# A convolution-and-attention layer on eight cores: warming products in TensorE's idle stretches of two stages, and bias copies moved to the start of the attention stage

## The chip, the cores and the metric

The kernel runs on all eight cores of one Trainium2 chip. A core has TensorE (PE in the rows, PEld its weight loads), VectorE (DVE), ScalarE (ACT), GpSimd (POOL) and SyncE (SP, which only issues DMAs here). The metric is the device time of the slowest core, in microseconds. No core waits for another one.

## The reference

The input is `x` of shape (2, 128, 64, 64): two images of 4096 tokens with 128 channels. Everything is computed in f32.

```python
x = x + conv(gn(x))                  # layer 0, on channels-last tokens
  # conv: y = ln(x)*g1 + be1; qkv = y @ qkv_w.T + qkv_b
  #       7x7 neighbourhood attention, 4 heads of 32, with a bias table; @ proj_w.T + proj_b
  #       x1 = ln(y)*g2 + be2 @ w1.T + bl1 + x
  #       u  = relu(ln(x1)*g3 + be3 @ w2.T + bl2)
  #       out = ln(u)*g4 + be4 @ w3.T + bl3 + x1
t = tokens(x)
n = ln(t)                            # layer 1, linear attention over the 4096 tokens
q, k = elu(n @ Wq.T + bq) + 1, elu(n @ Wk.T + bk) + 1; v = n @ Wv.T + bv
t = t + (q @ cumsum(k v)) / (q . cumsum(k) + 1e-6)
n = ln(t)                            # 8 experts of 128x128, the best 2 of each token
t = t + sum(gate_e * (n @ expert_w[e] + expert_b[e]))
```

## The kernel before, in words

Four cores share an image. Each of them computes the whole first layer of its image (all 8 bands of 512 tokens, `NBLK`); in the end each turns out its own two bands (`OWN`). The program is four stages, each an `nc.Block()` in which every engine runs a list of its own; semaphores order them, and at a block's end all engines meet before any starts the next block.

1. The first stage (lines 378 to 852) loads x, makes the group norm, the first layer norm, the keys and the values, and writes the values to DRAM (`vtok`, line 370) from where they are loaded in windows (line 312). It also prepares the constants. Three of the additive biases are kept as rows in `bias3`: each f32 row is split into a bf16 part, a second bf16 part of what is left, and the rest (`bhi[:, 0]`, `bhi[:, 1]`, `bres[:, 1]`). ScalarE's `split_biases` makes the parts in steps 2 and 5 and copies them into `bias3` in step 6 (two copies, line 605) and step 7 (one, line 608), by `SPLIT_AT`. The last thing on TensorE is `warm(TR[0])`.
2. The attention stage (lines 856 to 1181) walks over 64 pairs of head and strip group. TensorE makes scores (line 1097), turns the weights (line 1111) and weighs the values (line 1126); VectorE adds the table, ScalarE takes the exponential (line 1044), GpSimd divides (line 936). `project` and `project_w1` of earlier bands lie between. `project` starts with `bias(bank, "p")`, the first reader of `bias3`.
3. The layer stage (lines 1198 to 1405) is a pipeline of periods k = 1 to 10. In period k the bands e = k, f = k-1, c = k-2 and d = k-3 are at different steps. TensorE's list of a period is: `make_z2(e)` (line 255), turn `tn(c)` into the bank `TN_K`, turn `xn(e+1)` into the bank `XN`, the key bias and keys, turn u, (in k = 2 `project_w1` of the last band), the sums (line 1368), `values2`, `make_z3` (line 185). `tn(c)` is written half by VectorE (line 1316) and half by ScalarE (line 1294). Periods 1 and 2 carry the left-over work of the last two bands (`RESIDUAL`). The list ends with `warm(XN)`.
4. The last stage (lines 1408 to 1832) makes the linear attention, the gates and the experts of the core's two bands. VectorE's first instruction copies the core's keys out (line 1562, `dve_taken`), and TensorE's list begins by waiting for it and turning them (line 1733). At line 1809 stand the four warming products of the stage (`warm(G[2], 4)`).

`warm(bank, n)` (lines 188 to 192) issues n products of the identity with itself, 128 by 512, into a bank that nobody reads. One such f32 product stands in the trace as two MATMUL records.

Of the kernel before, what the change touches and what calls it, by code (L numbers as in the profile page):

```python
# [20 lines left out]
P = 128  # L21
# [48 lines left out]
def build(nc, x, xt, kept, prep, rows, rpb, laT, expw, rw, rb, expb, own, out):  # L70
    ctx = ExitStack()
    with ctx:
# [6 lines left out]
        def sem(name):  # L79
            return ctx.enter_context(nc.semaphore(name))  # L80
# [44 lines left out]
        rs = {k: sb(ctx, f"rs{k}", [P, NBLK, T]) for k in NORMS}  # L125
        nb = {k: sb(ctx, f"nb{k}", [P, NBLK, T]) for k in (3, 5)}
        attn_stored = sem("attn_stored")
        per = {}
        for name, n in dict(p_made=1, z1_made=1, x1_ready=T, x1b_ready=1,
                            xn_ready=T, xn_turned=1, xnT_ready=1, z2_made=1, uT_ready=1, u_turned=1, z3_made=1,  # L130
# [63 lines left out]
        def project(pe, bank, m):  # L194

            pe.wait_ge(attn_stored, m + 1)
            wait(pe, q_ready, min(m + 3, NBLK))
            done(pe, "x1_ready", m - 1)
            bias(bank, "p")
            inc(linear(bank, att[:, m], WP), "p_made")  # L200
# [90 lines left out]
        Q = sb(attn_mem, "Q", [P, 2, 2 * STRIPS, NQ])  # L291
        tab = sb(attn_mem, "tab", [P, 2, 3, HEADS, NK])
        V = sb(attn_mem, "V", [CHK, NCH, STRIPS, P])
        v_in = [sem(f"v_in{s}") for s in range(STRIPS)]
        v_out = [sem(f"v_out{i}") for i in range(VBUFS)]

# [81 lines left out]
        with ExitStack() as mem:  # L378
# [20 lines left out]
            bpc = sb(mem, "bpc", [P, 1])  # L399
            XPARTS = 4  # L400

            SPLIT_AT, REST_AT = {2: 0, 5: 1, 6: 2, 7: 3}, {5: 0, 7: 1}
            brow = sb(mem, "brow", [1, len(BIAS), P])
            bhi = sb(mem, "bhi", [1, 2, len(BIAS), P], BF16)
            bres = sb(mem, "bres", [1, 2, len(BIAS), P])
            stat = sb(mem, "stat", [P, NBLK, 6])
            mv = sb(mem, "mv", [P, 2])
            mom = sb(mem, "mom", [P, 2])
# [34 lines left out]
            gn_stats, gn_steps, gn_mom, gn_avg = (sem(n) for n in ("gn_stats", "gn_steps", "gn_mom", "gn_avg"))  # L443
            gn_var, gn_rstd, gn_done = (sem(n) for n in ("gn_var", "gn_rstd", "gn_done"))

            w_scaled, prep_made, w_copied, cols_done, rows_done, split_done = (
                sem(n) for n in ("w_scaled", "prep_made", "w_copied", "cols_done", "rows_done", "split_done"))
            wide_set, wide_turned, wide_ready, r_turned = (
                sem(n) for n in ("wide_set", "wide_turned", "wide_ready", "r_turned"))
            xt_in = [sem(f"xt_in{c}") for c in range(XTPARTS)]  # L450
            y_stats, y_mv, y_ve, y_rstd, y_ready, y_turned, y_stored = (
                sem(n) for n in ("y_stats", "y_mv", "y_ve", "y_rstd", "y_ready", "y_turned", "y_stored"))
            rest_done = sem("rest_done")
            q_scale = sem("q_scale")
            AHEAD = 4
            block = mem.enter_context(nc.Block())
# [124 lines left out]
            @block.scalar  # L581
            def _(act):
                act.dma_start(rpb_rows[:], rpb.rearrange("h a b -> (h a) b")).then_inc(small_in, 16)
                act.dma_start(unit[:], kept[0:RPBN, len(VEC) + P:len(VEC) + P + RPBN]).then_inc(small_in, 16)
                act.dma_start(row[:], rows).then_inc(small_in, 16)
                act.dma_start(own_band[:], own).then_inc(small_in, 16)
                act.wait_ge(column_steps, PICK_TURNED)
                nc.scalar.activation(rpb_in[:, 0:RPBN], RPB_TURNED, ACT.Copy).then_inc(column_steps, 1)
                act.wait_ge(column_steps, PICK_MADE)
                for n, bank in enumerate(PICKED):  # L590
                    nc.scalar.activation(picked[:, n * KC // 2:(n + 1) * KC // 2, :], bank, ACT.Copy).then_inc(column_steps, 1)

                def split_biases(part):

                    if part == 0:
                        act.wait_ge(rows_done, len(BIAS))
                        nc.scalar.activation(bhi[:, 0], brow[:], ACT.Copy).then_inc(split_done, 1)
                    elif part == 1:
                        act.wait_ge(rest_done, 1)
                        nc.scalar.activation(bhi[:, 1], bres[:, 0], ACT.Copy).then_inc(split_done, 1)  # L600
                    elif part == 2:
                        act.wait_ge(pool_set, 4)
                        act.wait_ge(split_done, 2)
                        for n in range(2):
                            nc.scalar.activation(bias3[32 * n:32 * n + 1, :, :], bhi[:, n], ACT.Copy).then_inc(split_done, 1)
                    elif part == 3:
                        act.wait_ge(rest_done, 2)
                        nc.scalar.activation(bias3[64:65, :, :], bres[:, 1], ACT.Copy).then_inc(split_done, 1)

                def affine(m):  # L610

                    if m < NBLK:
                        nc.scalar.activation(X[:, m * BLK:(m + 1) * BLK], X[:, m * BLK:(m + 1) * BLK], ACT.Identity,
                                             bias=gn_bias[:], scale=gn_scale[:]).then_inc(r_made, 1)

                def scale_weight(dst, src, g):
                    nc.scalar.activation(dst, src, ACT.Copy, scale=vec[:, VI[g]:VI[g] + 1]).then_inc(w_scaled, 1)

                def widened(n, part, bank):
                    act.wait_ge(wide_turned, n)  # L620
                    nc.scalar.activation(wide_rows[:, part, :].rearrange("p k n -> p (k n)"),
                                         bank[:, part.start * P:part.stop * P], ACT.Copy).then_inc(wide_ready, 1)

                def store_y(m):
                    if 0 <= m < NBLK:
                        wait(act, y_turned, m + 1)
                        nc.scalar.activation(Y[:, m * BROWS + PADT:(m + 1) * BROWS + PADT, R:R + W],
                                             TB[:].rearrange("p (r c) -> p r c", c=W), ACT.Copy).then_inc(y_stored, 1)

                act.wait_ge(gn_done, 1)  # L630
                affine(0)
                affine(1)
                act.wait_ge(kept_in, 16)
                act.wait_ge(prep_ready, 16)
                scale_weight(WK[:], wqkv_in[:, 1, :], "g1")
                scale_weight(WV[:], wqkv_in[:, 2, :], "g1")
                affine(2)
                widened(1, slice(0, 1), TB)
                act.wait_ge(q_scale, 1)
                nc.scalar.activation(WQ[:], wqkv_in[:, 0, :], ACT.Copy, scale=g1q[:]).then_inc(w_scaled, 1)  # L640
                scale_weight(w1g[:], w123_in[:, 0, :], "g2")
                scale_weight(w3g[:], w123_in[:, 2, :], "g4")
                affine(3)
                scale_weight(W2[:], w123_in[:, 1, :], "g3")
                act.wait_ge(pool_set, SET_ALL)
                for k in range(NBLK):
                    store_y(k)
                    affine(k + AHEAD)
                    if k == 0:
                        act.wait_ge(cols_done, 6)  # L650
                        widened(2, slice(1, len(WIDE)), VP[1])
                    if k:
                        for i in groups_of(k - 1):
                            store_v(act, VP[i % 2], i, vtok[:, i])
                    if k < NBLK - 1:
                        store_k(act, KP, k)
                    split_biases(SPLIT_AT.get(k))
# [198 lines left out]
        with ExitStack() as mem:  # L856
# [180 lines left out]
            def _(act):  # L1037
# [10 lines left out]
                def store_attn(m):  # L1048
                    if m >= 0:
# [2 lines left out]
                                             OP[:].rearrange("p (s r c) -> p s r c", s=STRIPS, c=QC),  # L1052
                                             ACT.Copy).then_inc(attn_stored, 1)

                for g in range(LEAD["exps"]):
                    exps(g)
                store_k(act, QP, NBLK - 1)
# [140 lines left out]
        with ExitStack() as mem:  # L1198
# [155 lines left out]
            def _(pe):  # L1354
# [24 lines left out]
                for k in PERIODS:  # L1379
                    e, f, c, d = bands(k)  # L1380
                    following = lagged(k + 1, 0)
                    if k == 1:
                        project(pe, P_Z1, LAST)
                    if e is not None:
                        make_z2(pe, Z2, e)
                    if c is not None:
                        done(pe, "tn_front", c)
                        done(pe, "tn_back", c)
                        done(pe, "rk_ready", c - 1)
                        inc(turned(TN_K, tn[:, c % 2]), "tn_turned")  # L1390
                    if following is not None:
                        turn_xn(pe, XN, following)
                    if c is not None:
                        done(pe, "tnT_ready", c)
                        bias(TN_K, "k")
                        inc(linear(TN_K, tnT[:, c], LW[:, 1, :]), "k_made3")
                    if e is not None:
                        turn_u(pe, U_T, e)
                    if k == 2:
                        project_w1(pe, P_Z1, LAST)  # L1400
                    sums(d)
                    values2(c)
                    if e is not None:
                        make_z3(pe, Z3, e)
# [3 lines left out]
        with ExitStack() as mem:  # L1408
# [319 lines left out]
            def _(pe):  # L1728
                mm, turn = nc.tensor.matmul, nc.tensor.transpose

                def turned(bank, src):
                    for t in range(T):
                        ins = turn(bank[:, tile(t)], src[:, tile(t)], ident)  # L1733
                    return ins

                pe.wait_ge(dve_taken, 1)
                for w in range(OWN):
                    turned(G[OWN + w], my_kf[:, w]).then_inc(k_turned, 1)
# [149 lines left out]
```

## Time and profile before

| | |
|---|---|
| median of 3 runs | 269.59 us (268.82 to 275.5) |
| profiled execution, its own time | 267.51 us |
| its span on the slowest core (core 4) | 265.7 us |
| span of the other cores | 261.2 (core 2) to 264.7 us (core 0) |
| PE / PEld busy on core 4 | 230.4 us (87%) / 171.7 us (65%) |
| DVE / ACT / POOL busy on core 4 | 186.6 / 175.7 / 153.5 us |
| mean granted clock of TensorE, core 4 | 0.967 |

The span is the time from the first to the last instruction of a core. The profiled execution's own time is 1.8 us above it. The granted clock is a share of full speed: 1.00 is 2.4 GHz, 0.50 is 1.2 GHz.

### The profile page before, as it was taken

The numbers are of one execution on the slowest core, as the hardware profiler recorded it, in microseconds if no ns is written. First come the engines' busy times: TensorE is split into PE (matmuls) and PEld (weight loads), VectorE is DVE, ScalarE is ACT, GpSimd is POOL, SyncE is SP. The second block draws the span as 40 slices with busy tenths as digits, with TensorE's granted clock in tenths as the row PEclk, the third lists the DMA queues.
The fourth block names the chain that finished last, engine by engine and source line by source line (L and its number), as shares of the span: only waits on it lengthen the run. The fifth ranks groups of instructions, "written<-read, shape, count | busy, mean of one in ns | idle before, by whom it ended". The sixth has DMA issues, their size and how long they took to land. (4 is left out here: it accounts for less than half of the span.)

```text
span 265.7 us, 9175 instructions; the slowest of 8 cores (261.2 to 265.7 us)
## 1 busy us (share of the span) xinstructions
PE 230.4 (87%) x3219; PEld 171.7 (65%) x3219; DVE 186.6 (70%) x1003; ACT 175.7 (66%) x519; POOL 153.5 (58%) x210
## 2 busy tenths in 40 slices
PE   0389999699999999999998888959999777998993
PEld 0376868368686868677777775839888764854331
DVE  1549895154668788878798675885877754766994
ACT  1055878568987787979799936756786645444553
POOL 5335698276758897979788862574455530030453
PEclk9999999759999999999999999976999999999999
DMA  6997594722222222400000000000000000000002
GB/s 136 309 269 202 121 244 113 197 76 73 69 85 85 83 82 68 140 5 5 2 4 4 2 4 2 0 1 2 1 0 4 0 0 2 0 0 1 4 0 80
DMA packets 18964, 16.46 MB, mean 62 GB/s; under 512 B 2965, under 2 KB 17254, under 8 KB 18918
## 3 DMA queue, kind: packets, MB, share of 16 engines
q1 hardware_dynamic: 18784, 15.86, 22.0%
q8 instruction: 26, 0.43, 0.7%
q14 instruction: 20, 0.16, 0.2%
q10 hardware_dynamic: 134, 0.02, 0.0%
HBM read 11.66 MB, written 4.20 MB: 60 GB/s over the span
## 5 line engine op out<-in xcount | busy, mean ns | idle before, releaser
L1044 ACT ACTIVATE E<-S,smin 128x140 f32<-128x140 f32 x128 | 51.1, 403 | 5.1 <-DVE smin L980 4.1
L936 POOL TENSOR_TENSOR FR<-E,erec 128x280 f32<-128x280 f32 x64 | 41.6, 655 | 19.1 <-DVE erec L989 18.7
L170 POOL TENSOR_TENSOR rs<-ve,halfneg 128x4 f32<-128x4 f32 x32 | 33.0, 1032 | 30.6 <-DVE ve L162 30.4
L1111 PE MATMUL PP<-keep,FR 128*112 128x128 f32 (+2 forms) x256 | 37.1, 283 | 3.0 <-DVE PT L969 2.2
L980 DVE CUSTOM_DVE_ANT_0 S<-SP,tab 128x140 f32<-128x140 f32 x128 | 33.0, 295 | 6.9 <-PE SP L1097 6.8
L969 ACT ACTIVATE PT<-PP 112x512 f32<-112x512 f32 x48 | 28.3, 589 | 14.0 <-PE PP L1111 14.0
L1111 PEld LDWEIGHTS PP<-keep,FR 128*112 128x112 f32 (+2 forms) x256 | 27.4, 129 | 12.0 <-issue 6.3
L1097 PE MATMUL SP<-KEY,Q 32*32 32x140 f32 x1024 | 24.3, 301 | 2.1 <-PEq L378 2.1
L1044 ACT ACTIVATION_READ_ACCUMULATOR E<-S,smin 128x1 f32 x128 | 24.5, 192 | 0.0
L1097 PEld LDWEIGHTS SP<-KEY,Q 32*32 32x32 f32 x1024 | 14.5, 107 | 13.8 <-issue 11.3
L989 DVE RECIPROCAL erec<-esum 128x2 f32<-128x2 f32 x64 | 10.2, 159 | 15.4 <-ACT E L1044 14.5
L1126 PE MATMUL OP<-PT,V 112*32 112x64 f32 x1024 | 17.6, 220 | 1.3 <-issue 1.3
L1126 PEld LDWEIGHTS OP<-PT,V 112*32 112x32 f32 x1024 | 15.1, 110 | 4.1 <-issue 4.0
L1495 POOL TENSOR_TENSOR half<-prod 128x256 f32<-128x256 f32 x8 | 5.8, 726 | 13.9 <-ACT prod L1533 13.9
L238 ACT ACTIVATE att<-rT,nb,rs 128x128 f32<-128x128 f32 x32 | 13.7, 483 | 0.0
L1489 POOL TENSOR_TENSOR rs<-ve,halfneg 128x4 f32<-128x4 f32 x2 | 2.0, 1011 | 19.4 <-DVE ve L1609 19.4
L572 POOL TENSOR_TENSOR trs<-tve,halfneg 128x4 f32<-128x4 f32 x8 | 8.1, 1009 | 7.8 <-DVE tve L739 7.7
L280 DVE SCALAR_TENSOR_TENSOR xT<-Z,rs,xT 128x128 f32<-128x128 f32 x28 | 7.9, 344 | 5.8 <-PE Z L185 3.7
L159 DVE BATCH_NORM_AGGREGATE mvs<-bn 128x2 f32<-128x6 f32 x128 | 11.7, 153 | 0.0
L664 DVE BATCH_NORM_STATS2 stat<-att 128x6 f32<-128x512 f32 x8 | 5.1, 685 | 8.8 <-DMA att<-in_x 8.8
L214 DVE SCALAR_TENSOR_TENSOR rT<-QP,rs,rT 128x128 f32<-128x128 f32 x24 | 6.8, 344 | 6.3 <-PE QP L185 5.6
L969 DVE COPY PT<-PP 112x512 f32<-112x512 f32 x16 | 10.9, 683 | 0.0
(316 smaller groups left out, 604.6 us busy)
## 6 DMA issues: line engine op xcount, KB each, us to landing
V<-values SPq DMA_DIRECT2D x72, 56.0 KB
att<-in_x SPq DMA_DIRECT2D x4, 512.0 KB, 8.1
xT<-in_xt SPq DMA_DIRECT2D x4, 512.0 KB, 14.6
values<-vtok SPq DMA_DIRECT2D x9, 224.0 KB, 3.5
tab<-bias_table SPq DMA_DIRECT2D x8, 210.0 KB
bias_table<-far SPq DMA_DIRECT2D x3, 210.0 KB
EW<-in_expw SPq DMA_DIRECT2D x1, 512.0 KB
out<-oT SPq DMA_DIRECT2D x4, 128.0 KB, 1.8
```

Of the source, the lines that this page charges most:

```text
L159: inc(nc.vector.bn_aggr(mvs[k][:, d, t, :], bn[k][:, d, t, :]), f"mv{k}")
L170: inc(nc.gpsimd.tensor_tensor(rs[k][:, m, :], ve[k][:, m % 2, :], halfneg[:], ALU.pow), f"rs{k}")
L238: inc(nc.scalar.activation(xn[:, m % 2, tile(t)], rT[:, m, tile(t)], ACT.Identity, bias=nb[3][:, m, t:t + 1], scale=rs[3][:, m, t:t + 1]), ...
L572: nc.gpsimd.tensor_tensor(trs[:, m % 2, :], tve[:, m % 2, :], halfneg[:], ALU.pow).then_inc(y_rstd, 1)
L936: nc.gpsimd.tensor_tensor(frames[:, g % DEEP], E[:, g % DEEP], erec[:, g % DEEP, :].unsqueeze(2).broadcast_to([P, 2, NK]), ALU.mult).then_ ...
L969: ins = nc.scalar.activation(dst, src, ACT.Copy) if on_act(g) else nc.vector.tensor_copy(dst, src)
L980: nc.vector.tensor_tensor_reduce(S[:, g % DEEP, t, :], SP[h][:, t * NK:(t + 1) * NK], tab[:, g // HEADS % 2, row_class(m, t), h, :], 1.0, ...
L989: nc.vector.reciprocal(erec[:, g % DEEP, :], esum[:, g % DEEP, :]).then_inc(rec_done, 1)
L1044: nc.scalar.activation(E[:, g % DEEP, t, :], S[:, g % DEEP, t, :], ACT.Exp, bias=smin[:, g % DEEP, t:t + 1], scale=-1.0, accum_out=esum[:, ...
L1097: ins = mm(SP[h][j * NQ:(j + 1) * NQ, t * NK:(t + 1) * NK], Q[hs, m % 2, 2 * s + t, :], KEY[hs, r0:r0 + KR, s * QC:s * QC + KC], start=Tru ...
L1111: ins = nc.tensor.transpose(PP[g % 2][0:keys_in, at:at + P], FR[:, g % DEEP, begin:begin + keys_in], ident)
L1126: ins = mm(OP[hs, 2 * NQ * s:2 * NQ * (s + 1)], V[:, m + c, s, hs], PT[:, (HEADS * n + h) % PTS, c, :, j * NQ:(j + 1) * NQ], start=c == 0, ...
```

## The change

Three edits. In the layer stage, period k = 3, three warming products into `XN` are issued after `make_z2` and ahead of the turning of `tn`. In the last stage one warming product into `G[2]` is issued ahead of the wait for `dve_taken`. The three copies into `bias3` leave steps 6 and 7 of the first stage and become the first three instructions of ScalarE's attention list; the parts `bhi` and `bres` and two semaphores live longer for that, and `project` waits for the copies.

```diff
@@ def project(pe, bank, m):
             pe.wait_ge(attn_stored, m + 1)
+            pe.wait_ge(split_done, 5)
             wait(pe, q_ready, min(m + 3, NBLK))
@@
-            SPLIT_AT, REST_AT = {2: 0, 5: 1, 6: 2, 7: 3}, {5: 0, 7: 1}
+            SPLIT_AT, REST_AT = {2: 0, 5: 1}, {5: 0, 7: 1}
@@ def split_biases(part):
-                    elif part == 2:
-                        act.wait_ge(pool_set, 4)
-                        act.wait_ge(split_done, 2)
-                        for n in range(2):
-                            nc.scalar.activation(bias3[32 * n:32 * n + 1, :, :], bhi[:, n], ACT.Copy).then_inc(split_done, 1)
-                    elif part == 3:
-                        act.wait_ge(rest_done, 2)
-                        nc.scalar.activation(bias3[64:65, :, :], bres[:, 1], ACT.Copy).then_inc(split_done, 1)
@@ attention stage, ScalarE
+                act.wait_ge(split_done, 2)
+                act.wait_ge(rest_done, 2)
+                for n, part in enumerate((bhi[:, 0], bhi[:, 1], bres[:, 1])):
+                    nc.scalar.activation(bias3[32 * n:32 * n + 1, :, :], part, ACT.Copy).then_inc(split_done, 1)
                 for g in range(LEAD["exps"]):
                     exps(g)
@@ layer stage, TensorE
                     if e is not None:
                         make_z2(pe, Z2, e)
+                    if k == 3:
+                        warm(XN, 3)
                     if c is not None:
                         done(pe, "tn_front", c)
@@ last stage, TensorE
+                warm(G[2])
                 pe.wait_ge(dve_taken, 1)
                 for w in range(OWN):
```

## Rows read from the trace of the kernel before

**Rows 1.** Core 4 by windows: length, each engine's busy time, PEclk, DMA share, GB/s

```profile
174.00:176.00 2.00, 0.16 (x1) 0.00 (x0) 1.93 (x17) 0.00 (x0) 1.62 (x2) 1.00 0.00 0
176.00:178.00 2.00, 1.00 (x4) 0.72 (x4) 0.99 (x5) 1.98 (x6) 1.99 (x2) 0.66 0.00 0
```

**Rows 2.** Timeline of PE, core 4, layer stage: start, length, [idle before <- releaser]

```profile
177.00 1.09 PE L229 MATMUL TN_K<-keep,tn 128*128 128x128 f32 x4 [2.84 <-DVE tn L1316]
...
186.44 0.60 PE L229 MATMUL TN_K<-keep,tn 128*128 128x128 f32 x4
...
192.83 0.60 PE L229 MATMUL TN_K<-keep,tn 128*128 128x128 f32 x4
```

**Rows 3.** The same stretch of PE on core 3

```profile
174.42 0.63 PE L229 MATMUL TN_K<-keep,tn 128*128 128x128 f32 x4 [2.84 <-DVE tn L1316]
175.92 1.12 PE L229 MATMUL XN<-keep,att 128*128 128x128 f32 x4 [0.87 <-ACT att L238]
...
184.33 0.60 PE L229 MATMUL TN_K<-keep,tn 128*128 128x128 f32 x4
```

**Rows 4.** The same stretch of PE on core 1

```profile
173.87 0.63 PE L229 MATMUL TN_K<-keep,tn 128*128 128x128 f32 x4 [2.85 <-DVE tn L1316]
...
182.33 0.60 PE L229 MATMUL TN_K<-keep,tn 128*128 128x128 f32 x4
```

**Rows 5.** A warming product in the chain that ended last, core 4

```profile
237.74 0.86 PE G L191 x2
```

**Rows 6.** The products of line 191 in the first stage: duration ns min/median/max

```profile
L191 PE MATMUL VP<-keep x4: 592/924/1061, 20.9 to 23.3; 128*128 128x512 f32 x4
```

**Rows 7.** Timeline of core 4, end of the layer stage and first instructions of the last

```profile
219.75 1.03 PE L191 MATMUL XN<-keep 128*128 128x512 f32 x2
...
221.96 0.69 DVE L1562 COPY rT<-kf 128x1024 f32 x1 [0.42 <-PEq L1198]
...
222.71 0.66 PE L1733 MATMUL G<-keep,rT 128*128 128x128 f32 x4 [1.94 <-DVE rT L1562]
```

**Rows 8.** PE of core 4 in the last stage, at its first warming products

```profile
233.25 1.03 PE L191 MATMUL G<-keep 128*128 128x512 f32 x2
```

**Rows 9.** PE of core 0 in the last stage, the same two places

```profile
219.23 0.66 PE L1733 MATMUL G<-keep,rT 128*128 128x128 f32 x4 [1.94 <-DVE rT L1562]
...
231.45 3.62 PE L191 MATMUL G<-keep 128*128 128x512 f32 x8
```

**Rows 10.** Core 0 by windows, columns as in rows 1

```profile
220.00:224.00 4.00, 4.00 (x13) 2.52 (x12) 0.69 (x1) 2.38 (x5) 0.00 (x0) 0.57 0.00 0
```

**Rows 11.** Timeline of ACT, core 4, end of the first stage and first exponential

```profile
46.10 1.05 ACT L605 ACTIVATE bias<-bhi 1x384 bf16<-1x384 bf16 x2
...
48.28 0.52 ACT L608 ACTIVATE bias<-bres 1x384 bf16<-1x384 f32 x1
51.11 0.41 ACT L1044 ACTIVATE E<-S,smin 128x140 f32<-128x140 f32 x1 [2.31 <-DVE smin L980]
```

**Rows 12.** SP's queue and PE, core 4, at the end of the first stage

```profile
48.78 0.50 SPq L370 DMA_DIRECT2D values<-vtok  x1
...
49.73 1.67 PE L1097 MATMUL SP<-KEY,Q 32*32 32x140 f32 x64 [2.09 <-PEq L378]
```

**Rows 13.** Waits of SP's queue, core 4, in the first stage: us in total, times, longest

```profile
SPq L370 <- ACT vtok L364: 0.2, 1, 0.2
```

**Rows 14.** Core 4 by windows, start of the attention stage, columns as in rows 1

```profile
50.00:60.00 10.00, 10.00 (x144) 5.66 (x126) 4.75 (x34) 6.13 (x26) 6.53 (x11) 0.52 0.42 117
```

**Rows 15.** First PE instruction of the attention stage, core 3

```profile
49.55 1.25 PE L1097 MATMUL SP<-KEY,Q 32*32 32x140 f32 x64 [2.08 <-PEq L378]
```

**Rows 16.** First PE instruction of the layer stage, by line, core 4

```profile
L1357 PE MATMUL SUM<-zero,ones x1: 231/231/231, 161.6 to 161.6; 96*128 96x129 bf16 x1
```

**Rows 17.** The same, core 3

```profile
L1357 PE MATMUL SUM<-zero,ones x1: 231/231/231, 159.0 to 159.0; 96*128 96x129 bf16 x1
```

**Rows 18.** A `project` in the attention stage, timeline of PE, core 4

```profile
74.06 0.38 PE L179 MATMUL QP<-bias,ones 96*128 96x512 bf16 x1
```

More of the change, by code:

```diff
@@ L127, in build @@
         attn_stored = sem("attn_stored")
+        split_done, rest_done = sem("split_done"), sem("rest_done")
         per = {}
@@ L293, in build @@
         V = sb(attn_mem, "V", [CHK, NCH, STRIPS, P])
+        bhi = sb(attn_mem, "bhi", [1, 2, len(BIAS), P], BF16)
+        bres = sb(attn_mem, "bres", [1, 2, len(BIAS), P])
         v_in = [sem(f"v_in{s}") for s in range(STRIPS)]
@@ L400, in build @@
             XPARTS = 4
-            SPLIT_AT, REST_AT = {2: 0, 5: 1, 6: 2, 7: 3}, {5: 0, 7: 1}
+            SPLIT_AT, REST_AT = {2: 0, 5: 1}, {5: 0, 7: 1}
             brow = sb(mem, "brow", [1, len(BIAS), P])
-            bhi = sb(mem, "bhi", [1, 2, len(BIAS), P], BF16)
-            bres = sb(mem, "bres", [1, 2, len(BIAS), P])
             stat = sb(mem, "stat", [P, NBLK, 6])
@@ L444, in build @@
             gn_var, gn_rstd, gn_done = (sem(n) for n in ("gn_var", "gn_rstd", "gn_done"))
-            w_scaled, prep_made, w_copied, cols_done, rows_done, split_done = (
-                sem(n) for n in ("w_scaled", "prep_made", "w_copied", "cols_done", "rows_done", "split_done"))
+            w_scaled, prep_made, w_copied, cols_done, rows_done = (
+                sem(n) for n in ("w_scaled", "prep_made", "w_copied", "cols_done", "rows_done"))
             wide_set, wide_turned, wide_ready, r_turned = (
@@ L452, in build @@
                 sem(n) for n in ("y_stats", "y_mv", "y_ve", "y_rstd", "y_ready", "y_turned", "y_stored"))
-            rest_done = sem("rest_done")
             q_scale = sem("q_scale")
```

## The prediction, written before the run

> **What bounds the kernel now.** I read the list of core spans first, because the metric is the slowest core: core 4 with 265.7 us, core 0 next with 264.7. Then, for every core, the windows with the granted clock, since two of the three edits are about nothing else. Then the timeline of PE around each place where that clock falls, and last the first barrier between stages.
>
> TensorE is busy in 87% of core 4's span, and through the attention and layer stages it is what the others wait for, so what its products cost at the granted clock is on the path. The clock is not always the full one. The reader is to see three places. In period k = 3 of the layer stage TensorE stands idle for 2.84 us, until VectorE has written `tn` [rows 2]; the clock is 1.00 (2.4 GHz) while it idles and falls to 0.50 (1.2 GHz) just about when work comes back, which is the 0.66 of the next window [rows 1]. That is so on all eight cores: the idle stretch is 2.84 to 2.86 us on each, here shown for cores 3 and 1 too [rows 3, 4]. In the last stage TensorE idles 1.94 us around the stage's barrier; core 0 falls to a clock of 0.57 in the following 4 us [rows 9, 10], cores 1 and 5 do the same, the other five do not. At the start of the attention stage, after about 2.1 us of idling, core 4 (and core 6) falls: 0.52 over 10 us [rows 14]. Core 3 idled the same 2.08 us and did not [rows 15].
>
> **Layer stage, three products in k = 3.** From one turning of `tn` to the next, core 4 takes 186.44 - 177.00 = 9.44 us in k = 3 and 192.83 - 186.44 = 6.39 in k = 4 [rows 2]. Core 3 takes 9.91 in k = 3 [rows 3], the longest of the eight, core 1 takes 8.46, the shortest [rows 4]. Not all of the excess is the clock: in k = 3 the turning of `xn` waits 0.87 us for ScalarE also where the clock is still full [rows 3], and the change leaves that. So a k = 3 at full clock is 6.39 + 0.87 = 7.26 us, and what the fall costs is 2.18 us on core 4, 2.65 on core 3, 1.20 on core 1. I worked the period through for VectorE and ScalarE as well: `va` of band 0 holds the sums back by at most 0.2 us and nothing else is late, so TensorE remains the bound of the period and the gain stays in the stage.
>
> The products themselves: one takes 0.86 us of TensorE at full clock [rows 5], three take 2.59 us. They can start at once when `make_z2` has ended and they end 2.84 - 2.59 = 0.25 us before `tn` is there, on every core, since the idle stretch is the same. Cost: nothing, hidden by the wait for VectorE. If that cover were gone, it would be up to 2.6 us. They write `XN`, which ScalarE has already read by then, since `make_z2` waits for that very copy; no new wait. With 0.25 us of idle left in place of 2.84 I take it that the clock stays, so the term is -2.2 us on core 4.
>
> **Last stage, one product.** Core 4 lost nothing here; it gets from the first turning to the first warming product of line 1809 in 233.25 - 222.71 = 10.54 us, core 0 in 231.45 - 219.23 = 12.22 [rows 7 to 9]. The difference, 1.68 us, is the price of the fall, and it is on the path, since the chain of core 4's last stage runs through these products. The new product leaves the barrier with everything else (VectorE's copy starts at 221.96) and takes 0.86 us, so TensorE is free at about 222.75, where before the first turning started at 222.71 [rows 7]. The cover is all but used up: a cost of 0 to 0.1 us, I take 0.05. The idle stretch goes from 1.94 to some 1.1 us. Term on core 4: +0.05; on cores 0, 1 and 5: about -1.6 if the clock stays.
>
> **The bias copies.** They are 1.05 us for two and 0.52 for the third [rows 11], 1.57 us, taken off ScalarE's end of the first stage and put at its start of the attention stage. What that is worth at the barrier depends on who comes last there. On core 4 it is SP's queue, not ScalarE: SP's last issue ends at 48.78 + 0.50 = 49.28, TensorE starts 0.45 us later at 49.73, while ScalarE's last copy had ended at 48.80 [rows 11, 12]. SP issues without a pause here and waited only 0.2 us for ScalarE's last store of values [rows 13]; that much comes forward. On cores 2, 5, 6 and 7 ScalarE is last, and there the end could come forward by up to 1.05 us (the two copies ahead of the last store); these are not the slowest cores. Term on core 4: -0.2.
>
> At the new place the copies stand ahead of the first exponential. ScalarE idled 2.31 us before that [rows 11], but part of this lies before the barrier: from 49.70 the copies run to 51.27, the first exponential started at 51.11. So it comes 0.16 us later, and since exponential, reciprocal and the next score follow each other in turn at the start, all that comes behind on ScalarE, VectorE and GpSimd moves by as much; TensorE stands once for a `FR` of GpSimd in this first band, so I count it in full: +0.16. Nothing else is queued behind them, no DMA is issued, and no table is loaded for a copy. `project` gets one more wait in each of its 8 calls, on a semaphore long since at its value. Its bias product starts without an idle gap behind the three waits it has now [rows 18]; I take 0, and as an upper end 8 x 0.04 = 0.3 us, an estimate from the 0.03 to 0.04 us that handovers take in the chain of core 4.
>
> **The sum.** On core 4: -2.2 - 0.2 + 0.16 + 0.05 = -2.2 us, which makes 263.5 of 265.7 us, and 265.3 of the execution's own 267.51. The median of the runs shown, 269.59, is 2.1 us above that execution; I put the change against the median. Another run has another slowest core, and in three of eight cores the last stage gives 1.6 us more: 3/8 x 1.6 = 0.6, of which I take 0.4, because the slowest core is picked after the fact. So -2.6 us: 267.0 us, faster by 1.0%. This case's own bounds are -1.2 (the least that any core lost in k = 3) to -3.8 us (core 4's -2.2 with the full 1.6), 265.8 to 268.4.
>
> **Rivals.**
>
> The fall at the start of the attention stage goes as well. Core 4 takes 161.6 - 49.73 = 111.9 us from there to the layer stage, core 3 159.0 - 49.55 = 109.4 [rows 12, 15 to 17]: the fall costs 2.4 us. For it: the idle stretch before it gets shorter, by 0.2 us on core 4 and by up to 1 us where ScalarE came last. Against it: 1.9 us of idling remain on core 4, and three cores with 1.7 to 2.1 us did not fall, so length is not all that decides. If it goes, core 4 ends near 261.1 and core 0 becomes the slowest with 264.7 - 1.5 (its own k = 3) - 1.6 (last stage) = 261.6, which is -4.1: 265.5 us. In the Trainium skill, "TensorE: Matmul & The Clock Gate", the section "What's actually happening" puts the whole penalty of ramping under 1% of a typical kernel's span, an estimate of at most 2.7 us here. By that rule this rival couldn't be, as all falls of a core together would be worth no more than the forecast. The trace does not agree: core 4's two falls cost 2.2 + 2.4 = 4.6 us, 1.7% of its span [rows 2, 12, 14 to 17]. So the rule takes nothing from this rival's chance.
>
> The change doesn't do what it says: identity products do not keep the clock, or a fall comes elsewhere in the same period. For it: in the last stage three cores fell although a warming product ran right before the idle stretch (on core 4 it is the one at 219.75 [rows 7]). Against it: there 1.94 us of idling still followed, in k = 3 only 0.25 would. Only the attention edit and the small costs remain, about 0: 269.6 us.
>
> The copies cost more than they give: a ScalarE 0.16 us late draws out TensorE's gaps in the first band, and the attention fall comes on a core that was spared. That is +2.4 on such a core against the -2.6: about 269.4 us.
>
> Slower than before: the products run at the low clock. Then one is about 1.7 us, twice 0.86 (the four records of the first stage average 924 ns against 592 [rows 6]), three are 5.2 us, 2.3 more than the idle stretch holds; and the one in the last stage overruns its cover by 0.9 us, which lies on the chain. With nothing saved that is +3.2: 272.8 us, slower by 1.2%. It decides at one point: whether the clock is already low when `make_z2` ends, at 177.00 - 2.84 = 174.16 on core 4. The window from 174 to 176 still shows 1.00 [rows 1], so it speaks against this.
>
> **How the numbers follow.** Forecast 0.50 (265.8 to 268.4). Attention fall gone as well 0.22 (265.5, down to 264.5 with the scatter of the start). Products without effect 0.11 (269.6). Copies cost more 0.08 (269.4). Products at low clock 0.04 (272.8). The rest, 0.05, is the scatter of the loads at the start, on either side. The range is 264.6 to 269.7: it holds the forecast, the first rival and the two that end near 269.5. Two per cent, 5.4 us, is about what a measurement of this kernel can tell from no change; faster than that would need more than both falls of core 4 gone: 0.06. Slower by more than 2% has only scatter behind it: 0.02. Within: 0.92.
>
> **What would show it.** Right: on all cores k = 3 takes about 7.3 us from turning to turning with the clock at 1.00, and the products end before `tn`; the last stage takes 10.5 to 10.6 us to its warming products on all eight; SP ends the first stage on the cores with the latest barrier; the first exponential starts 0.1 to 0.2 us later after the barrier. Wrong: a clock under 1.00 in or behind k = 3, a turning of `tn` that waits for the products, a layer stage not shorter than the 61.1 us of core 4, or a slowest core set by its start, where DMA loads, not these edits, decide.

## The result and the profile after

The changed kernel takes 266.19 us (median of 20 runs) beside 269.65 us of the kernel before, measured anew in 20 runs. The ratio is 0.9897 with a 95% interval of 0.9862 to 0.9933: 1.0% faster, some 2.8 us, where 2.6 were forecast (267.0 us). A second measurement beside the last experiments gave 0.9924 (0.9896 to 0.9952), some 2.0 us. Some executions, whatever the kernel, run in a slower state: they are in the medians, but in no ratio and in no other number that is taken over executions here. Both are within the 2% that stood for "no change".

The spans and granted clocks of the cores come first. Seven of eight cores end between 259.3 and 261.6 us; before, all eight ended between 261.2 and 265.7. One core, number 1, ends at 265.4 with the lowest clock, and sets the time.

```profile
core 0: 259.6 us, clock 0.993
core 1: 265.4 us, clock 0.980
core 2: 260.4 us, clock 0.999
core 3: 259.3 us, clock 1.000
core 4: 261.6 us, clock 1.000
core 5: 260.7 us, clock 0.999
core 6: 259.9 us, clock 1.000
core 7: 261.4 us, clock 1.000
```

**Period k = 3.** The timeline of PE on core 4 (start, length, idle before and who ended it), which answers to [rows 2]:

```profile
170.98 1.02 PE L257 MATMUL Z<-att,W 128*128 128x512 f32 x2
171.84 2.75 PE L192 MATMUL XN<-keep 128*128 128x512 f32 x6
174.85 0.63 PE L231 MATMUL TN_K<-keep,tn 128*128 128x128 f32 x4 [0.26 <-issue]
176.34 0.66 PE L231 MATMUL XN<-keep,att 128*128 128x128 f32 x4 [0.87 <-ACT att L240]
...
182.30 0.60 PE L231 MATMUL TN_K<-keep,tn 128*128 128x128 f32 x4
```

The three products fill the stretch and end 0.26 us before `tn` is there. The clock, which stood at 0.66 in the window where the work came back [rows 1], stays at full speed (length, busy time of each engine, granted clock, DMA share, GB/s):

```profile
174.00:176.00 2.00, 1.22 (x6) 0.42 (x4) 0.99 (x6) 2.00 (x6) 2.00 (x2) 1.00 0.00 0
176.00:178.00 2.00, 1.66 (x14) 1.57 (x15) 1.93 (x13) 1.35 (x3) 0.20 (x1) 1.00 0.02 4
```

From one turning of `tn` to the next are 182.30 - 174.85 = 7.45 us, on all eight cores, where it was 8.46 to 9.91 [rows 2 to 4]. The layer stage, from its first product (at 159.45 us on core 4) to the first turning of the last stage (218.66), is 59.2 us long on every core; before it was 60.1 to 61.6.

**The head of the last stage.** Core 4 again, PE and DVE, beside [rows 7]:

```profile
215.61 1.03 PE L192 MATMUL XN<-keep 128*128 128x512 f32 x2
...
217.72 1.10 PE L192 MATMUL G<-keep 128*128 128x512 f32 x2 [1.09 <-PEq L1195]
...
217.83 0.69 DVE L1561 COPY rT<-kf 128x1024 f32 x1 [0.42 <-PEq L1195]
...
218.66 0.60 PE L1732 MATMUL G<-keep,rT 128*128 128x128 f32 x4
...
229.14 3.62 PE L192 MATMUL G<-keep 128*128 128x512 f32 x8
```

The idle stretch is 1.09 us in place of 1.94. The first turning starts 0.83 us behind VectorE's copy, before 0.75 [rows 7], and the way from there to the next warming products is 229.14 - 218.66 = 10.48 us, on all eight cores. It was 12.22 on core 0 [rows 9].

**The first barrier.** ScalarE, SP's queue and PE of core 4, beside [rows 11, 12]:

```profile
49.91 1.07 ACT L1051 ACTIVATE bias<-bhi 1x384 bf16<-1x384 bf16 x2 [2.04 <-PEq L382]
...
51.01 0.52 ACT L1051 ACTIVATE bias<-bres 1x384 bf16<-1x384 f32 x1
51.55 0.41 ACT L1037 ACTIVATE E<-S,smin 128x140 f32<-128x140 f32 x1
```

```profile
48.96 0.47 SPq L374 DMA_DIRECT2D values<-vtok  x1
```

```profile
49.88 1.25 PE L1094 MATMUL SP<-KEY,Q 32*32 32x140 f32 x64 [1.79 <-PEq L382]
```

TensorE's last key product ahead of the barrier, in the changed kernel and in the kernel before:

```profile
44.88 1.04 PE L352 MATMUL KP<-Y,WK 128*128 128x512 f32 x2
```

```profile
44.43 1.04 PE L348 MATMUL KP<-Y,WK 128*128 128x512 f32 x2
```

SP's last issue ends at 49.43 and TensorE starts 0.45 us later, as before. From the key product to the attention stage are 49.88 - 44.88 = 5.00 us, before 49.73 - 44.43 = 5.30: the barrier came 0.30 us earlier. The first exponential starts 1.67 us behind TensorE's first product; before it was 51.11 - 49.73 = 1.38 [rows 11, 12]. The copies cost 0.29 us there.

**What makes core 1 the slowest.** Its window behind the barrier, its first product of the attention stage and its first of the layer stage:

```profile
50.00:60.00 10.00, 10.00 (x131) 5.67 (x112) 4.80 (x35) 7.35 (x29) 6.52 (x11) 0.50 0.39 106
```

```profile
49.53 1.69 PE L1094 MATMUL SP<-KEY,Q 32*32 32x140 f32 x64 [2.07 <-PEq L382]
```

```profile
L1354 PE MATMUL SUM<-zero,ones x1: 230/230/230, 163.3 to 163.3; 96*128 96x129 bf16 x1
```

The first product of the layer stage on core 4:

```profile
L1354 PE MATMUL SUM<-zero,ones x1: 230/230/230, 159.5 to 159.5; 96*128 96x129 bf16 x1
```

It idled 2.07 us at the barrier, and through the next ten microseconds it ran at 1.2 GHz. Its attention stage took 163.3 - 49.5 = 113.8 us, core 4's took 159.5 - 49.9 = 109.6. So the fall of the clock that none of the three edits meets is what set the time of this execution, and it cost 4.2 us here.

### The profile page after: what moved, and what is told of

It is laid out like the page before. It is cut to its first block and busy times, and to the rows that moved or that the text cites. A ratio compares the mean times of both kernels' runs of the same rounds, so it can differ in the third digit from the quotient of the medians.

```text
span 265.4 us, 9197 instructions; the slowest of 8 cores (259.3 to 265.4 us)
## 1 busy us (share of the span) xinstructions
PE 231.9 (87%) x3227; PEld 170.8 (64%) x3227; DVE 186.7 (70%) x1003; ACT 175.6 (66%) x519; POOL 153.4 (58%) x210
```

## The experiments

They ran on three chips, each group beside its own runs of the kernel before. On the first: each edit alone, and one product in k = 3. On the second: five products in k = 3, the copies between the exponentials, and two or three products at the end of the first stage. On the third: the changed kernel again, two products at the head of the last stage, two at the end of the first stage again, and the products without the copies. In all of them I counted on how many cores the clock falls in four places: at the start of the attention stage, in k = 3, at the head of the last stage, and among the gates at 238 to 245 us.

### Three products in k = 3 alone

```diff
 (the kernel before)
+                    if k == 3:
+                        warm(XN, 3)
```

> The kernel before with the three products in k = 3 alone. My theory (the gain is the clock kept in k = 3): k = 3 takes 7.45 us at a granted clock of 1.00 on all eight cores, and the time falls by 1.2 to 2.7 us, ratio 0.990 to 0.996; falls of the clock in the last stage stay (three of eight cores before). Rival (the gain came from the copies, through an earlier start of the attention stage): ratio 0.998 to 1.002 although k = 3 is shorter, because another core is the slowest.

266.85 us, ratio 0.9965 (0.9935 to 0.9996). k = 3 is 7.45 us on all eight cores and the layer stage 59.1. The time fell by 0.9 us (0.1 to 1.7 by the interval), where I expected 1.2 to 2.7, though every core gained 1.0 to 2.5 us in the stage. Core 7, the slowest with 264.9 us, shows why: it had both of the other falls, 0.66 at the start of the attention stage and 0.60 at the head of the last.

```profile
50.00:60.00 10.00, 9.61 (x126) 5.84 (x125) 4.88 (x35) 7.61 (x32) 8.38 (x12) 0.66 0.28 78
220.00:224.00 4.00, 3.71 (x11) 2.26 (x12) 0.98 (x3) 1.91 (x5) 0.00 (x0) 0.60 0.02 4
```

With the fall common to all cores gone, the time is that of the core which has the others. The spans of all executions agree: their mean over the eight cores fell by 1.8 us (264.0 to 262.2), the slowest core's only by 1.2 (266.3 to 265.1).

### The product at the head of the last stage alone

```diff
 (the kernel before)
+                warm(G[2])
                 pe.wait_ge(dve_taken, 1)
```

> The kernel before with the one product at the head of the last stage alone. My theory: no core falls at 218 to 221 us, the way from the first turning to the first warming products is 10.5 us on all eight; the slowest core gains 0 to 1.6 us, ratio 0.995 to 1.000. Rival (the product keeps nothing, the clock there was kept in the changed kernel by a layer stage that ended differently): some cores still fall in the last stage and the ratio is 0.999 to 1.001.

267.06 us, ratio 0.9972 (0.9940 to 1.0005). No core falls there, and all eight take 10.47 to 10.49 us from the first turning to the next warming products. The theory holds; the time alone would not tell it from nothing. On core 0 (PE):

```profile
220.06 1.10 PE L191 MATMUL G<-keep 128*128 128x512 f32 x2 [1.09 <-PEq L1198]
221.00 0.60 PE L1733 MATMUL G<-keep,rT 128*128 128x128 f32 x4
```

### The bias copies alone

```diff
 (the kernel before)
-            SPLIT_AT, REST_AT = {2: 0, 5: 1, 6: 2, 7: 3}, {5: 0, 7: 1}
+            SPLIT_AT, REST_AT = {2: 0, 5: 1}, {5: 0, 7: 1}
 (the three copies ahead of the first exponentials, the wait in project)
```

> The kernel before with the copies moved alone. My theory: SP's queue ends the first stage on half of the cores, so the attention stage starts at most 0.3 us earlier there and up to 1 us earlier where ScalarE was last; the first exponential comes 0.3 us later behind the barrier; the sum is about 0, ratio 0.997 to 1.002. Rival (shorter idling of TensorE ahead of the attention stage keeps the clock there): no core falls at 50 us and the ratio is 0.990 to 0.995.

267.70 us, ratio 0.9991 (0.9965 to 1.0017): nothing that these runs can tell, as the theory has it; the interval leaves room for up to 0.9 us. SP's queue now ends the stage on all eight cores, with TensorE's start 0.41 to 0.46 us behind its last issue. TensorE idled 0.52 to 1.79 us at the barrier; the shortest is that of core 7 (PE):

```profile
49.84 1.25 PE L1094 MATMUL SP<-KEY,Q 32*32 32x140 f32 x64 [0.52 <-PEq L382]
```

The first exponential comes 1.67 to 1.68 us behind this product, and the attention stage is 109.6 us or more, against 109.3. No core fell at 50 us in this trace, which is what the rival said too, but the time did not follow, and none fell there in the trace of the experiment before this one either, where the copies had not moved.

### One product in k = 3

```diff
 (the changed kernel)
-                        warm(XN, 3)
+                        warm(XN, 1)
```

> The changed kernel with one product in k = 3 in place of three: 0.9 us of work, then 2 us of idling. If any work in the stretch were enough, no core falls in k = 3 and the time is that of the changed kernel (ratio 0.990 to the kernel before). If the idling itself has to be short, as I think (in the last stage of the kernel before 1.94 us of idling was enough for three of eight cores to fall), then one to four cores fall in k = 3 and the ratio is 0.992 to 0.996.

267.36 us, ratio 0.9964 (0.9932 to 0.9996). Seven of eight cores fall, where I expected one to four. Core 2, PE and the window:

```profile
171.53 1.02 PE L192 MATMUL XN<-keep 128*128 128x512 f32 x2
174.53 0.63 PE L231 MATMUL TN_K<-keep,tn 128*128 128x128 f32 x4 [1.98 <-DVE tn L1313]
...
184.44 0.60 PE L231 MATMUL TN_K<-keep,tn 128*128 128x128 f32 x4
```

```profile
176.00:178.00 2.00, 1.97 (x8) 1.82 (x9) 1.93 (x11) 1.03 (x2) 0.29 (x1) 0.50 0.00 0
```

With 1.98 us of idling left, this core takes 9.91 us for k = 3, as long as the slowest core without any product [rows 3]. Over the eight cores the layer stage takes 60.6 us in the mean, in the kernel before 60.7. It is the filling of the stretch that keeps the clock, not the presence of work in it.

### Five products in k = 3

```diff
 (the changed kernel)
-                        warm(XN, 3)
+                        warm(XN, 5)
```

> The changed kernel with five products in k = 3 in place of three: 4.3 us of work in an idle stretch of 2.84. My theory (the cover is the wait for VectorE and is used up at 2.84 us): the turning of tn comes 1.5 us later behind make_z2, ScalarE catches up meanwhile and the 0.87 us that the turning of xn waits in k = 3 go, so the layer stage is 59.2 + 1.5 - 0.9 = 59.8 us; time 0.6 us above the changed kernel, ratio to the kernel before 0.992. Rival (TensorE's time is plainly added): layer stage 60.7 us, ratio 0.995.

263.64 us, ratio 0.9854 (0.9817 to 0.9891). The turning comes 16.70 us behind the first product of the stage, in the changed kernel 15.40: 1.3 us late. But the stage is 59.4 us, only 0.2 longer. PE of core 5:

```profile
171.02 4.47 PE L192 MATMUL XN<-keep 128*128 128x512 f32 x10
175.33 0.60 PE L231 MATMUL TN_K<-keep,tn 128*128 128x128 f32 x4
...
181.71 0.60 PE L231 MATMUL TN_K<-keep,tn 128*128 128x128 f32 x4
```

k = 3 is then 6.38 us, as long as k = 4: not only the 0.87 us for ScalarE go, but also the time by which `va` held up the sums. So the theory's way was right and its 59.8 us too high; the rival's 60.7 is out. The time was expected 0.6 us above the changed kernel's and came out lower. That is not shown to be a gain: the changed kernel did not run on this chip, the interval here overlaps that of its first measurement but not that of its second (0.9896 to 0.9952), there are only four runs, and the stage itself is longer. Why the time was lower stays open.

### Two products at the head of the last stage

```diff
 (the changed kernel)
-                warm(G[2])
+                warm(G[2], 2)
```

> The changed kernel with two products at the head of the last stage in place of one. My theory (one product fills the cover, the wait for VectorE's copy, and hides; a second one lies wholly on the chain that sets the end): the first turning starts 0.8 to 0.9 us later behind VectorE's copy, the last stage takes 0.8 to 0.9 us more from the barrier, ratio to the kernel before 0.992 to 0.994. Rival (TensorE's start there is not what the end hangs on): 0.9897 as for the changed kernel.

266.95 us, ratio 0.9903 (0.9867 to 0.9940), beside 0.9924 for the changed kernel on the same chip; the time does not separate the two. The trace does: on core 4 the first turning starts 1.70 us behind VectorE's copy in place of 0.83, so the cover ends with one product.

```profile
215.12 1.96 PE L192 MATMUL G<-keep 128*128 128x512 f32 x4 [1.09 <-PEq L1195]
215.22 0.69 DVE L1561 COPY rT<-kf 128x1024 f32 x1 [0.42 <-PEq L1195]
...
216.92 0.60 PE L1732 MATMUL G<-keep,rT 128*128 128x128 f32 x4
```

From the start of the layer stage to that turning are 60.1 us on all eight cores, 0.9 more, and what follows is as long as before. The expected price is shown in the trace, the expected ratio was not.

### The copies between the exponentials

```diff
 (the changed kernel)
                 for g in range(LEAD["exps"]):
                     exps(g)
-                (the three copies ahead of this loop)
+                    nc.scalar.activation(bias3[32 * g:32 * g + 1, :, :], parts[g], ACT.Copy).then_inc(split_done, 1)
```

> The changed kernel with one bias copy behind each of the first three pairs of exponentials in place of all three ahead of them. My theory (the copies delay the chain of exponential, reciprocal and next score by 0.3 us, and ScalarE's idle gaps of 0.66 us between the first exponentials would hold one copy of 0.52 each): the first exponential starts 1.38 us behind TensorE's first score as in the kernel before, TensorE's idle gap before the third score is 0.62 us again, the attention stage is 0.2 to 0.3 us shorter than in the changed kernel (109.4 on most cores). Rival (the delay is absorbed, the longer attention stage has another cause such as the wait in project): it stays at 109.6. The time can't tell this: ratio 0.988 to 0.990.

264.92 us, ratio 0.9911 (0.9882 to 0.9940). My theory missed. The attention stage got longer, 110.1 us at the least against 109.6. ScalarE of core 4:

```profile
50.62 0.41 ACT L1037 ACTIVATE E<-S,smin 128x140 f32<-128x140 f32 x1 [3.64 <-DVE smin L973]
...
52.23 0.41 ACT L1037 ACTIVATE E<-S,smin 128x140 f32<-128x140 f32 x1 [0.25 <-DVE smin L973]
...
53.79 0.41 ACT L1037 ACTIVATE E<-S,smin 128x140 f32<-128x140 f32 x1
...
54.72 0.52 ACT L1053 ACTIVATE bias<-bres 1x384 bf16<-1x384 f32 x1
55.26 0.70 ACT L357 ACTIVATE KEY<-QP,bk 128x512 f32<-128x512 f32 x1
```

The first two copies do hide in gaps: the second and third pair of exponentials start 1.61 and 3.17 us behind the first, in the changed kernel 1.57 and 3.14. The third copy stands where ScalarE has no gap: the keys behind it start 55.26 - 49.16 = 6.10 us behind TensorE's first score, in the changed kernel 55.49 - 49.88 = 5.61. That is 0.5 us, and the attention stage is longer by as much. TensorE waits for it at the fourth group of scores, where it did not wait in the changed kernel (PE of core 4):

```profile
49.16 1.25 PE L1094 MATMUL SP<-KEY,Q 32*32 32x140 f32 x64 [1.95 <-PEq L382]
...
57.57 0.72 PE L1094 MATMUL SP<-KEY,Q 32*32 32x140 f32 x32 [0.43 <-DVE smin L973]
```

Ahead of the first exponential 1.3 of the 1.6 us of copies lie under a wait; here the third copy lies under none. The expected ratio, 0.988 to 0.990, was missed as well.

### Two products at the end of the first stage

```diff
 (the changed kernel)
-                warm(TR[0])
+                warm(TR[0], 2)
```

> The changed kernel with two warming products at the end of the first stage in place of one. My theory (what is left is the fall of the clock at the start of the attention stage, and the idle stretch of up to 2.1 us ahead of it is its cause): the stretch is 0.9 us shorter where SP's queue ends the stage, at most 1.2 us, no core falls at 50 us, and the time is 1 to 2 us under that of the changed kernel: ratio 0.982 to 0.987. Rival (the fall comes from what TensorE does in the first microseconds behind the barrier, small tiles with 0.9 us and 0.6 us of idling between): one or two cores still fall at 50 us, ratio 0.989 to 0.991.

264.06 us, ratio 0.9875 (0.9839 to 0.9910). No core falls at 50 us. TensorE's idle stretch ahead of the stage is 0.30 to 1.22 us. The ratio lies just above the 0.982 to 0.987 that the theory said, and its interval overlaps that of the changed kernel, so it ran again in the last group.

### Three there, and the copies between

```diff
 (the changed kernel, with the copies between the exponentials)
-                warm(TR[0])
+                warm(TR[0], 3)
```

> Both: three warming products at the end of the first stage and the copies between the exponentials. The idle stretch at the barrier is 0.3 to 0.6 us on every core. On cores where SP was last the attention stage starts when it did, on the others up to 1.1 us later, as late as the products end. My theory: no core falls at 50 us, ratio 0.981 to 0.987; rival as for two products: falls stay, ratio 0.989 to 0.992.

265.76 us, ratio 0.9935 (0.9911 to 0.9960), where the theory said 0.981 to 0.987: it missed, and the ratio is higher than that of the copies between alone (0.9911) and of two products alone (0.9875) on the same chip. The idle stretch at the barrier is 0.30 us on every core, so the products themselves now end the stage, 5.24 us behind the last key product on all eight; where SP's queue ended it, that was after 3.7 to 5.6 us, depending on the core. The copies keep their price. Three products without the copies between were not run. No core fell at 50 us, in k = 3 or at the head of the last stage; the trace is not in the counts below.

### The changed kernel again, and two products again

> The changed kernel itself, beside the next ones on the same chip. Ratio 0.986 to 0.993 as in its first measurement; k = 3 of 7.45 us and 10.48 us at the head of the last stage on all eight cores; one or two of the cores fall at the start of the attention stage.

> The changed kernel with two warming products at the end of the first stage, a second time, beside the changed kernel. If the fall at the start of the attention stage is what is left and the product keeps the clock: no core falls at 50 us, and 0.3 to 0.6% faster than the changed kernel on the same chip. Rival (it was chance that no core fell there in the one profile): the two are equal within 0.2%.

The changed kernel: 266.08 us, ratio 0.9924, with 7.45 us for k = 3 and 10.48 at the head of the last stage on all eight cores; one core falls at 50 us, all as expected. With two products at the end of the first stage: 264.75 us, ratio 0.9869 (0.9825 to 0.9912), 0.5% less by the medians, as expected, though the two intervals overlap and the time alone does not prove it; none falls. Its core 4 (PE, then the window behind the barrier):

```profile
45.57 1.89 PE L192 MATMUL TR<-keep 128*128 128x512 f32 x4
47.76 1.25 PE L1094 MATMUL SP<-KEY,Q 32*32 32x140 f32 x64 [0.30 <-PEq L382]
```

```profile
50.00:60.00 10.00, 7.95 (x163) 5.65 (x162) 6.18 (x42) 8.67 (x36) 8.69 (x13) 1.00 0.32 89
```

The executions without a trace say the same by the mean clock of each core. A mean of 0.981 or less, as on core 1 of the profile after, stands in 28 of the 208 core spans of the changed kernel (both measurements), and in 1 of 120 with two products at the end of the first stage (the two runs and the next one). That one, 0.977 on core 0 in an execution of 265.79 us, shows that a long loss can still come; where it was lost no trace tells.

### The products without the copies

```diff
 (the kernel before)
-                warm(TR[0])
+                warm(TR[0], 2)
 (three products in k = 3, one at the head of the last stage)
```

> The kernel before with the warming products alone: three in k = 3, one at the head of the last stage, and two in place of one at the end of the first stage; the bias copies stay where they were. My theory (moving the copies is worth nothing on the slowest core): the attention stage takes 109.3 us, 0.3 less than in the changed kernel, and starts up to 0.9 us later on cores where ScalarE ends the first stage; the ratio is that of the changed kernel with two products, within 0.2%. Rival (the earlier start is worth its 0.3 us): 0.3% slower than that.

264.55 us, ratio 0.9860 (0.9797 to 0.9924): the medians of this and of the kernel with the copies moved lie 0.1% apart, but the interval is wide, 0.6% to either side. The attention stage is 109.3 us on the cores where nothing disturbs it. So no worth of moving the copies shows, as in the third experiment; a few tenths of a per cent either way stay possible. Five of its eight cores fall among the gates instead; core 5:

```profile
240.00:244.00 4.00, 4.00 (x9) 1.73 (x9) 3.41 (x14) 1.56 (x7) 1.18 (x2) 0.69 0.02 4
```

### The counts

Cores on which the clock falls, over thirteen traces (the two profiles and eleven of the experiments):

| place | kernels | falls |
|---|---|---|
| k = 3 | no product | 24 of 24 |
| | one product | 7 of 8 |
| | three or five | 0 of 72 |
| head of the last stage | no product | 7 of 24 |
| | one or two | 0 of 80 |
| start of the attention stage | one product at the end of the first stage | 11 of 80 |
| | two | 0 of 24 |

In the last place the idle stretch ahead of the stage differs from core to core. With one product it was 0.52 to 2.41 us: the eleven cores that fell had idled 1.36 to 2.09 us, 40 others that idled 1.36 us or longer did not fall, and none of the 29 that idled less fell. With two products it was at most 1.22 us. So what the second product did is told as well by the length of the stretch that it left.

## Why the prediction was right, point by point

**k = 3.** The forecast had the cause, the place and the cover: products of 2.6 us in a stretch of 2.84, 0.25 us left, no fall of the clock. The turning starts when it did. The size was off: a period at full clock was put at 7.26 us and is 7.45. The sum 6.39 + 0.87 left out two things: the sums start 0.30 us later behind the turning of u than in k = 4, held up by `va` of band 0 (named in the prediction, at 0.2 us and at no cost), and the turning of `xn` starts 1.05 us later, of which 0.35 come back because the key bias then waits no longer for `tnT`. So the term is -2.0 us on core 4's period, not -2.2, and by stages 61.1 - 59.2 = 1.9. Three experiments bear the cause out: the products alone give the 7.45 us, one product leaves 1.98 us of idling and gives almost nothing, and five keep the clock too and lengthen the stage by only 0.2.

**Head of the last stage.** Forecast: no cost, or up to 0.1, and 1.6 us on the cores that fell. Measured: 0.08 us at the first turning, 10.48 us on every core in place of 10.5 or 12.2. The cover was as thin as said: a second product is 0.87 us on the chain.

**The bias copies.** Forecast: -0.2 at the barrier and +0.16 behind it, about nothing. The barrier is SP's on core 4, as said, and came 0.30 us earlier; that is one pair of executions, and the way from the last key product to the attention stage differs between cores by more than that. The delay was mis-sized too, 0.29 in place of 0.16: ScalarE's copies start behind the barrier at 49.91 with TensorE's first product, not ahead of it at the 49.70 that I took, and they take 1.62 us with the gaps between them. Both terms were too small by about 0.1 us, so that the sum of nothing came out right by luck. The copies alone gave a ratio of 0.9991. That the new wait in `project` costs nothing was not tried by itself; the 0.3 us by which the attention stage is longer with the edit is already the 0.29 us of the copies.

**From core 4 to the median.** The forecast put 0.4 us on top for the cores that fell in the last stage. Alone, the edits gave 0.35%, 0.28% and 0.09%, together 0.7%; the whole gave 1.0% and 0.8%, with intervals wide enough for both. The first experiment missed its own expectation because one edit on the common loss leaves the slowest core with the others. So the sum was right in its causes, but its parts are not what the parts are worth to the slowest core: the -2.2 us of k = 3 gave 0.9 alone, the 0.4 us of the last stage 0.7. On the third chip the mean span over the eight cores fell by 3.0 us (264.0 to 261.0) and the slowest by 2.5 (266.5 to 264.0). That 2.6 were forecast and 2.8 and 2.0 measured is closer than this way of adding up one core's terms could promise, and in part luck.

**The rivals.** The products kept the clock wherever they filled the stretch, so the rival of no effect, with the one of products at the low clock, is out. (The 924 ns that the latter reads from rows 6 are a median, not a mean; nothing hangs on it.) The fall at the start of the attention stage did not go with this change: core 1 still idled 2.07 us and fell. Its price, 2.4 us from core 4, is that of one case: on the eleven cores that fell, the attention stage was 0.6 to 5.1 us longer than the shortest of its kernel, on seven of them by 1.6 us at most, on core 1 of the profile after by 4.2. (The 5.1 us hold a second fall, at 110 us.) The prediction also took the idling before this fall to be about 2.1 us on both cores that fell; on core 6 it was 1.53. With one product more the fall did not come in three traces.

The rival that the copies cost more, by a fall on a core that was spared, has nothing for it. Core 1, which had not fallen before, fell in the profile after. But in the traces with one product at the end of the first stage, 4 of 24 cores fell there with the copies in their old place and 7 of 56 with the copies moved.

In the kernel before, core 4's two falls cost 2.4 + 1.9 = 4.3 us, 1.6% of its span, and in the changed kernel the one fall of core 1 cost 4.2 us, again 1.6%. The Trainium skill, "TensorE: Matmul & The Clock Gate", section "What's actually happening", puts the ramp penalty under 1% of a typical kernel's span. That sentence stands behind its account of the first matmuls of a kernel; the prediction stretched it to falls in the middle of one, and these numbers are of such falls. So they do not contradict it, and it bore on no rival.

**What stays open.** Some cores take 109.8, 110.3 or 110.6 us for the attention stage without any fall of the clock, others 109.6. Core 5 of the run with two products at the head of the last stage took 112.2, and set the time of that execution. I did not look into that. And the falls among the gates, 0.8 us each, come and go between kernels (0 to 5 of eight cores).

## What to carry to other kernels

Look for TensorE's idle stretches of about 2 us that another engine ends, see in the granted clock whether it falls behind them, and fill them with products that end just before the wait does; a filling that left 1.98 us of 2.84 gave almost nothing. Where the time is that of the slowest of eight cores, an edit that helps every core in one place shows in full only when the falls that hit single cores at random are met too. A copy moved off one engine's end of stage can pay only if that engine was the last at the barrier, and its new place has to be under a wait, not in front of a run without gaps.

## What the runs showed of the hardware

An idle stretch of 1.98 us brought the clock to 1.2 GHz on seven of eight cores in k = 3, one of 1.94 us on 7 of 24 at the head of the last stage, and one of 0.3 to 1.2 us ahead of the attention stage, with two products before it, on none of 24. With one product there, stretches from 1.36 to 2.09 us were followed by a fall on eleven cores, and stretches from 1.36 to 2.41 us on 40 others were not. So the length of the stretch is not all that decides; what else does, these runs don't settle. A fall at the start of the attention stage cost core 1 of the changed kernel 4.2 us, at 0.50 over ten microseconds; core 4 of the kernel before, at 0.52 over the same ten [rows 14], lost 2.4. Why the two differ stays open.
